# Early feed-forward transfers issued behind the last stored rows, and one key-placing instruction behind the second query block

### Which function is being tuned?

```python
w = cond_weights[conditions]                        # one 64x64 mix per sequence
h = einsum('bct,bcd->bdt', x, w)
q, k, v = h @ Wq + bq, h @ Wk + bk, h @ Wv + bv     # 16 heads, 8 key heads of 32
q, k = rope(q), rope(k)
mask = the 32 tokens of each head with the largest sigmoid(h @ Wr + br)   # half of 64
x = x + softmax(where(mask, q k / sqrt(32), -inf)) v @ Wo + bo
g = x @ W.T + scaling * (x @ A[adapter].T) @ B[adapter].T
gate, up = g @ dequant(gate_W).T, g @ dequant(up_W).T      # 4096 wide, 4-bit codes
x = x + (gelu_tanh(gate) * up) @ dequant(down_W).T
```

### What was edited?

In the last pass, four transfers (three matrices and the second gate and up weights) move from before the pass to behind the second store of hidden rows in it. The next store moves ahead of four further matrix loads. In every pass with a head, ScalarE's fourth placing of low key parts moves behind the evacuation of the second query block (`rope_bias(it, t + 1, 3)`).

```diff
@@ sync, iteration(t) @@
                 if t > 0:
                     store_hidden(t - 1, 0)
+                if t == NT - 1:
+                    for q in h_stored:
+                        sp.wait_ge(q, NE * 16)
+                    load_mat(0, H_B11)
+                    load_gate_up(1)
+                    load_mat(0, H_B21)
+                    load_mat(0, H_T2)
                 if t < NT - 1:
                     bias(t + 1)
                 evacuated(sp, t, "o0")
@@ sync, behind the passes @@
             sp.wait_ge(scores_full, NT * NP)
             sp.wait_ge(residual_ready, NT)
-            for q in h_stored:
-                sp.wait_ge(q, NE * 16)
-            load_mat(0, H_B11)
-            load_gate_up(1)
-            load_mat(0, H_B21)
-            load_mat(0, H_T2)
             iteration(NT - 1)
 
+            store_hidden(NT - 2, 1)
             for h in (H_T3, H_T1, H_B22, H_T4):
                 load_mat(0, h)
-            store_hidden(NT - 2, 1)
             evacuated(sp, BEHIND, "h3")
             load_down(0)
@@ scalar, iteration(t) @@
                 if do_head:
                     k_place(t + 1, LO, (0, 1))
                     rope_bias(it, t + 1, 2)
-                    k_place(t + 1, LO, (2, 3))
-                    for n in (3, 4, 5):
+                    k_place(t + 1, LO, (2,))
+                    rope_bias(it, t + 1, 3)
+                    k_place(t + 1, LO, (3,))
+                    for n in (4, 5):
                         rope_bias(it, t + 1, n)
                 rows_high(t, 0)
```

### What does the profiler show before the change?

One profiled execution on the slowest core, in us unless ns is written; L12 is line 12 of the kernel. 1 busy time (PEld: TensorE's weight loads), 2 busy tenths in 40 slices (PEclk: granted clock), 3 DMA queues, 4 the chain that ended last, 5 costly groups with the idle time before them and its releaser, 6 DMA issues.

```text
span 2621.9 us, 38647 instructions
## 1 busy us (share of the span) xinstructions
PE 2550.4 (97%) x13824; PEld 2154.2 (82%) x13824; DVE 1957.6 (75%) x3084; ACT 880.0 (34%) x1498; POOL 933.6 (36%) x1157
## 2 busy tenths in 40 slices
PE   5899999999799999999999999999999999999999
PEld 5788888888688888888888888888888888888887
DVE  6988888888588888888888888888654545545554
ACT  4455545545322222222222222222222222222222
POOL 3445343424445565465555555645300000000000
PEclk9999999999999999999999999999999999999999
DMA  4233232333889897975698659856557444574562
GB/s 125 74 110 114 92 110 94 113 97 118 324 332 345 312 335 262 339 294 213 233 340 292 242 214 326 317 216 239 199 208 270 161 174 159 200 276 162 199 246 105
DMA packets 167377, 562.27 MB, mean 214 GB/s; under 512 B 21784, under 2 KB 81048, under 8 KB 134560
## 3 DMA queue, kind: packets, MB, share of 16 engines
q1 hardware_dynamic: 131872, 458.10, 48.2%
q0 software_dynamic: 35328, 101.82, 10.4%
HBM read 427.27 MB, written 132.51 MB: 214 GB/s over the span
## 4 chain that ended last, share of the span: by engine, by line
PE 83%; DVE 9%; ACT 4%; issue 2%; DMA 1%; DVEq 0%; SPq 0%; POOL 0%; ACTq 0%
PE down L877 27%; PE bank_a L860 26%; PE bank_b L860 13%; PE bank_c L860 7%; PE proj L681 6%; ACT k_diagonal L965 3%; PE scores L722 2%; DVE rope_sin L1209 1%; DVE rope_in L1211 1%; DVE rope_in L1214 1%; DVE rope_sin L1212 1%; PE proj L692 1%; DMA h_scratch<-h_out 1%; ACT rope_in L950 1%; DVE q_parts L1222 1%
## 5 line engine op out<-in xcount | busy, mean ns | idle before, releaser
L877 PE MATMUL down<-d_slot,inter_parts 128*128 128x512 f32 x3072 | 737.4, 389 | 0.0
L877 PEld LDWEIGHTS down<-d_slot,inter_parts 128*128 128x128 f32 x3072 | 576.6, 188 | 119.7
L1092 ACT ACTIVATE copy_p<-bank_a 128x512 f32<-128x512 f32 x384 | 229.6, 598 | 746.0 <-PE bank_a L860 746.0
L1430 DVE TENSOR_TENSOR acc<-down,acc 128x512 f32<-128x512 f32 x512 | 349.9, 686 | 67.9 <-PE down L877 60.5
L860 PE MATMUL bank_a<-h_ahead,gu_slot 128*128 128x512 f32 x1536 | 390.2, 389 | 2.0 <-ACT copy_p L1092 1.0
L860 PE MATMUL bank_a<-h_once,gu_slot 128*128 128x512 f32 x1536 | 390.0, 389 | 1.8 <-ACT copy_p L1092 1.8
L860 PEld LDWEIGHTS bank_a<-h_ahead,gu_slot 128*128 128x128 f32 x1536 | 288.0, 188 | 63.1 <-ACT copy_p L1092 1.9
L860 PEld LDWEIGHTS bank_a<-h_once,gu_slot 128*128 128x128 f32 x1536 | 288.1, 188 | 62.4 <-ACT copy_p L1092 2.6
L1415 DVE TENSOR_TENSOR up<-gate,up 128x512 f32<-128x512 f32 x256 | 209.4, 818 | 89.8 <-ACT gate L1102 76.1
L579 POOL TENSOR_TENSOR lut_v<-lut_v,signed_scale 128x512 f32<-128x512 f32 x96 | 123.8, 1289 | 395.5 <-DVE lut_v L1182 395.0
L1109 ACT ACTIVATE inter_parts<-up 128x512 fp32r<-128x512 f32 x256 | 160.3, 630 | 260.3 <-PE down L877 174.6
(11 more groups left out here) (122 smaller groups left out, 3470.1 us busy)
## 6 DMA issues: line engine op xcount, KB each, us to landing
gu_slot<-w_scratch SPq DMA_DIRECT2D x128, 1792.0 KB, 7.6
d_slot<-d_scratch SPq DMA_DIRECT2D x64, 1024.0 KB, 9.7
w_scratch<-w_parts POOLq DMA_DIRECT2D x96, 512.0 KB, 3.0
h_ahead<-h_scratch SPq DMA_DIRECT2D x36, 1024.0 KB, 12.5
h_scratch<-h_out SPq DMA_DIRECT2D x32, 896.0 KB, 5.1
h_once<-h_scratch SPq DMA_DIRECT2D x27, 1024.0 KB, 7.8
acc<-out SPq DMA_DIRECT2D x18, 1024.0 KB, 5.5
out<-acc SPq DMA_DIRECT2D x18, 1024.0 KB, 12.4
```

What stands on the lines that cost most here:

```text
L877: ins = pe.matmul(bank[:], inter_parts[:, j, u, q, e * P:(e + 1) * P], d_slot[m % 2][:, j, part, :], start=(j == 0 and i == 0), stop=(j == ...
L1092: act.activation(copy[:], bank_a[n % 2][:], ACT.Copy).then_inc(copied, 1)
L1430: dve.tensor_tensor(acc[:, q, e], down[turn % 4][:], acc[:, q, e], ALU.add).then_inc(acc_added, 1)
```

### What were the times without the change?

| What | Value |
|---|---|
| Time, median of three runs | 2628.22 us (2627.75 to 2628.59) |
| Profiled execution: its own time | 2623.44 us |
| Profiled execution: its span | 2621.9 us |
| TensorE busy | 2550.4 us, 97% of the span |
| VectorE busy | 1957.6 us, 75% |
| ScalarE busy | 880.0 us, 34% |
| Chain that ended last: TensorE, VectorE, ScalarE, DMA | 83%, 9%, 4%, 1% |
| Chain that ended last: key placing, L965 | 3% |
| Mean DMA rate over the span | 214 GB/s |
| DMA rate in 5 us slices, 655 to 670 us | 356, 406, 393 GB/s |
| First feed-forward product starts | 696.11 us |

### What did the forecast say?

The prediction took each pass to be bound by waits from TensorE to ScalarE, VectorE and back, and the transition by ScalarE's store wait. 9 us from passes plus 5 us from the transition gave 14 us: 2614 us, range 2609.5 to 2619.5.

### What happened to the run time?

Change in run time: -0.26%.

The changed kernel takes 2623.55 us (median of 14 runs, 2619.45 to 2625.6), and the kernel before 2629.35 us in 14 runs beside it (2627.3 to 2633.87). The ratio is 0.9974, with a 95% interval of 0.9967 to 0.9981: faster by 0.26%, some 6.8 us, about half of the forecast 14 (the two medians lie 5.8 us apart).

A forecast was written before the change was run, and what follows sets the result against it.

The forecast's parts named there:

- The key placing is on the chain, and its move starts the rotation earlier: In each token-stage pass, moving the 0.63 us key placing behind the second query block's evacuation starts the rotation 0.65 us earlier.
- What bounds the gain: In the pass near 400 us: query products end near 399.8, evacuation could start at 400.05; TensorE nearly ready at the scores.
- Fifteen passes: Token stage: 0.6 us gained in each of the fifteen of sixteen passes that have a next one, 9 us.
- The stores first free ScalarE, and the feed-forward stage starts 5 us earlier: At the transition: ScalarE's 7.72 us store wait goes, evacuation comes 3.8 us earlier, TensorE's transposes and feed-forward 5 us earlier.
- The later transfers are ready near 697 us, just ahead of their use near 700 us: At the transition: transfers start about 15 us later, near 669; some 10 MB at 360 GB/s take 28 us.
- The strongest rival of the prediction: At the transition: 10 MB at 214 GB/s take 48 us, first feed-forward unit waits 16 us, 2630 us; within 0.2%: chance 0.06.

### Why the forecast gain was halved

The main cause: of the two halves of the change only the key placing moves the time. Alone it takes the kernel to 2623.45 us, the same as both together (2623.55 us); the kernel before took 2629.35 and 2630.58 us in its two series. The moved transfers alone gain nothing (2631.98 us, 1.0007 of the time before, 0.9998 to 1.0016). In the traces they start the feed-forward stage some 6 us earlier and lose that and 3 us more in its first units, where TensorE waits for matrices and for a copy held up by a store, and these come through DMA engines that are full from 664 us on.

Point by point:

- **The key placing is on the chain, and its move starts the rotation earlier.** Right. The prediction counted 0.6 us in each of fifteen passes, 9 us. From the fourth pass's scores on, twelve passes took 469.83 us instead of 476.59, which is 0.56 us less each; five further kernels with this move took 469.64 to 469.99 us, and one without it 476.84. What bounds the gain was also named rightly: TensorE was nearly ready, and the chain of waits now runs through it with 0.24 us left.
- **Fifteen passes.** Wrong by two. Between the first and third scores nothing was gained (46.21 us before and 46.29 after, then 44.02 and 43.98). These passes decode two units of weights where the others decode one, and the chain of the changed kernel there goes through VectorE's selection of keys (MATCH_REPLACE8, L1242) into the rotation. The trace before showed it already: VectorE stood idle only 0.17 us ahead of this rotation in either of the two passes, and 1.36 us in the pass near 400 us that the prediction read, so there was hardly a wait to shorten. Thirteen passes at 0.56 us are 7.3 us, not 9. In the two traces the last scores start 6.7 us earlier, because the changed kernel's first ones came 0.6 us later.
- **The stores first free ScalarE, and the feed-forward stage starts 5 us earlier.** Right: ScalarE's wait of 7.7 us is gone, TensorE's idle time fell from 6.9 to 1.5 us, and the first feed-forward product starts 12.5 us earlier, 6.7 from the passes and 5.8 from this.
- **The later transfers are ready near 697 us, just ahead of their use near 700 us.** This step failed. The rate was not the fault: 360 GB/s was taken, and the eight 4 us slices from 664 to 696 us show 372 on average. The bytes were. The prediction counted 10 MB; from 664 us until the last matrix was used at 698.3 us, 12.9 MB moved: 12.0 in SyncE's queue and 0.9 in GpSimd's. SyncE's ten transfers from the first early one to the last matrix are 10.1 MB in units of 1,024 KB, which is 10.6 in the unit of the rates; the other 1.4 in its queue are the store ahead of them and loads issued behind. With the 6.7 us of the passes added back, the last matrix came at about 705 us on the old clock, 8 us later than forecast. TensorE waited 5.4 us for four matrices.
- **What was not seen at all.** A store of hidden rows stands behind the same transfers, and the prediction put no wait for it in its sum. ScalarE waits 4.8 us for it, in front of a copy for which TensorE waits 4.2 us. Products behind such waits also run at a lower granted clock, 0.81 and 0.57 in the 4 us slices where six products took 2.70 and 2.93 us in place of 1.62 to 1.65.

So 6.7 and 5.8 us earlier, and 8.9 us given back, leave 3.65 us in the pair of traces. From the first down product on all eight traced kernels take 1894.6 to 1894.8 us, so the stretch from the last scores to that product holds the whole cost of the moved transfers. The waits do not come from one instruction. With the early transfers put between the two stores, the matrices were in time, ScalarE waited 9.4 us for a store instead, and the time stayed at 2624.26 us. With ScalarE's copy put ahead of its wait, TensorE waited 3.7 us for the next weights, and the time stayed at 2624.86 us. In all these the first down product follows the last scores after 82.0 to 83.0 us, for 79.0 with the transfers in their old place. Only fewer bytes shortened it: with the last four matrices loaded by half, 2 MB less, it fell to 77.2 us. The same half in the kernel with the key placing alone moved it by 0.2 us, to 78.7. The times of these two runs, 2617.14 and 2619.83 us, do not show this difference: by the ratios to the kernel before, each is some 4 to 5 us under its kernel with full matrices, with overlapping intervals. That the bytes set the stretch is thus shown by single traces and not by the times.

The strongest rival of the prediction, transfers at 214 GB/s and 16 us of waiting, did not come: the rate in this stretch was 372 GB/s. (10 MB at 214 GB/s take 47 us; the prediction has 48.)

What stays open: the traces put the cost of the moved transfers at 3 us, while the times of the key placing with and without them are equal within their intervals, which leave room for some 3 us either way. The moved transfers alone cost between -0.5 and 4.2 us by their interval. And how the 1.4 MB of SyncE's other transfers divide was not separated.

### What carries over to other kernels?

Where a wait for a store is removed by sending large loads later, count every byte that moves before the last of them is used, of all queues and in the unit of the rate, and divide by the rate of a full stretch; if the DMA engines then have no idle time left, the wait moves to the next consumer. Look at the DMA share by slices of a few microseconds in both traces: an earlier start of the consumer is worth something only if the transfers had room in front of it. And a gain per pass is multiplied only by those passes in which the waiting engine stands idle that long: here the chain before showed the same key placing in the first pass too, but with 0.17 us of waiting behind it in place of 1.36.

### What did the runs show of the hardware?

From 668 to 708 us the DMA engines of the changed kernel held 345 to 436 GB/s in 4 us slices, at a busy share near 1. The Trainium skill's page "DMA: Bandwidth & Descriptors", under "Specifications", gives a fabric ceiling of 435 GB/s; the trace agrees at this grain, its best 4 us slice is 436, while one slice of 2.2 us reads 456, above that figure.

An issue itself can take long behind many transfers. SyncE's issue of one matrix load, which takes 0.33 to 0.83 us at the transition of the kernel before, took 8.25 us behind the early transfers and the stores (timeline of the changed kernel), and 8.49 to 8.88 us in the three further kernels with this order, with half the bytes in that load too. The three loads behind it were issued after that:

```profile
675.08 8.25 SPq L431 DMA_DIRECT2D h_ahead<-h_scratch  x1
...
683.38 1.63 SPq L431 DMA_DIRECT2D h_once<-h_scratch  x3
```

TensorE's granted clock goes with the differences between single executions. The pass that ends near 175 us took 39.68 us in the kernel before and 41.17 us with the key placing alone, whose chain there has twelve score products in 2.88 us, where the kernel before has 1.62:

```profile
135.83 2.88 PE scores L722 x12
```

In the stretch from 134 to 178 us the clock was 1.00 in the one and 0.96 in the other. The Trainium skill's page "TensorE: Matmul & The Clock Gate", under "Part 1", gives 1.2 and 2.4 GHz as the two levels; the ratio of the two durations, 1.8, fits a stretch mostly at the lower one. In the six kernels with the key placing moved, this pass took 39.03 and 39.05 us at a clock of 1.00 in that stretch, 41.17 and 41.27 at 0.96, and 42.14 and 42.21 at 0.92 and 0.93. Of the 14 timed executions of the changed kernel, the four under 2621.3 us have a mean clock of 0.993 to 0.995, and the ten others, from 2623.0 us up, 0.991 to 0.993. What lowers the clock in one execution and not in another is not shown. A pair of single traces is therefore no measure of a change of this size.
